# Inverse deviations on VectorE by threes, and output stores held to TensorE's count

## The edit

Tiles 6 to 35 get their inverse deviations on VectorE in groups of three, the last group's operations six to a step; tiles 36 to 38 start on ScalarE. GpSimd does no power past tile 5. Normalisation stands five steps behind from tile 12 on. The store of tile t from 14 on also waits until TensorE has finished the up product of tile t + 7 (at most of the last tile), and the fill behind the stores of tiles 0 to 13 and some scatters is three iotas of 128x4 in place of a memset of 128x408. VectorE's load of a weight offset moves to the end of its step.

```diff
@@ -100,7 +100,8 @@
         w2_parts = w2_sb[:, :].rearrange("p (e x) -> p e x", e=E)
         b1_rows = sb("b1_rows", [E * FC, P])
         minus_half = sb("minus_half", [P, 6])
-        apart = sb("apart", [P, 408])
+        APART = 3
+        apart = sb("apart", [P, APART, GT], I32)
         region = sb("region", [P, E])
         region_up = sb("region_up", [P, E])
 
@@ -358,24 +359,25 @@
         GA, GB = 4, 6
         NA, NB = [-((E * (P - 1) - g * GT * P) // P) for g in (GA, GB)]
         assert NA < XS < NB < NT and (NT - XS) * RW <= T * D and (NB - XS) * RW <= 2 * GT * D
-        BATCHES = [range(0, 6), range(29, 32), range(32, 34), range(34, 37)]
-        ROOTS = [range(t, t + 4) for t in range(6, 26, 4)] + [range(26, 29)]
+        BATCHES = [range(0, 6)]
+        ROOTS = [range(t, t + 3) for t in range(6, NT - 3, 3)]
         ROOT_OF = {t: n for n, tiles in enumerate(ROOTS) for t in tiles}
         ROOT_STEPS = 12
-        ROOT_FROM = {tiles[-1] + 1 + i: (n, 4 * i) for n, tiles in enumerate(ROOTS) for i in range(ROOT_STEPS // 4)}
-        ALONE = BATCHES[-1][-1] + 1
-        assert ALONE == NT - 2
+        ROOT_FROM = {tiles[-1] + 1 + i: (n, 4 * i, 4) for n, tiles in enumerate(ROOTS[:-1]) for i in range(3)}
+        ROOT_FROM |= {NT - 3: (len(ROOTS) - 1, 0, 6), NT - 2: (len(ROOTS) - 1, 6, 6)}
+        ALONE = NT - 3
+        assert ROOTS[-1][-1] == ALONE - 1
         LAST_OF = {tiles[-1]: j for j, tiles in enumerate(BATCHES)}
         BATCH_OF = {t: j for j, tiles in enumerate(BATCHES) for t in tiles}
-        LAST_ROWS = len(BATCHES[-1])
-        MOST_ROWS = max(len(tiles) for tiles in BATCHES)
-        NORMALISED_IN = {s: (s - 6,) for s in range(6, 28)}
-        NORMALISED_IN |= {28: (22, 23), 29: (24,), 30: (25,), 31: (26,), 32: (27, 28), 33: (29, 30), 34: (31,), 35: (32, 33)}
-        POWER_BEFORE = {27: 1, 30: 2, 34: 3}
-        assert MOST_ROWS <= 6
-        assert sorted(t for tiles in NORMALISED_IN.values() for t in tiles) == list(range(ALONE - LAST_ROWS))
+        NORMALISED_IN = {s: (s - 6,) for s in range(6, 17)}
+        NORMALISED_IN |= {17: (11, 12)}
+        NORMALISED_IN |= {s: (s - 5,) for s in range(18, 35)}
+        NORMALISED_IN |= {35: (30, 31), 36: (32,)}
+        assert sorted(t for tiles in NORMALISED_IN.values() for t in tiles) == list(range(ALONE - 3))
         assert all(BATCHES[BATCH_OF[t]][-1] <= s if t in BATCH_OF else ROOTS[ROOT_OF[t]][-1] + 3 <= s
                    for s, tiles in NORMALISED_IN.items() for t in tiles)
+        FILLED = 14
+        UP_BEFORE_STORE = [min(t + 8, NT) for t in range(NT)]
 
 
         def row_slot(t):
@@ -571,16 +573,19 @@
             kept = [0]
 
             def keep_apart():
-                reach(pool, apart_set, kept[0])
-                g_.memset(apart[:, :], 0.0).then_inc(apart_set, 1)
+                reach(pool, apart_set, APART * kept[0])
+                for i in range(APART):
+                    g_.iota(apart[:, i, :], pattern=[[1, GT]], base=0, channel_multiplier=0).then_inc(apart_set, 1)
                 kept[0] += 1
 
             def store(t):
+                if t >= FILLED:
+                    pool.wait_ge(hid_pre, UP_BEFORE_STORE[t])
                 pool.wait_ge(y_ready, t + 1)
                 g_.indirect_dma_start(out=out_rows, out_offset=bass.IndirectOffsetOnAxis(ap=row_slot(t)[:, D:D + 1].bitcast(I32), axis=0),
                                       in_=row_slot(t)[:, 0:D], in_offset=None, bounds_check=last_token,
                                       oob_is_err=False).then_inc(stored, 16)
-                if t < 10:
+                if t < FILLED:
                     keep_apart()
 
             def pair_sum(u):
@@ -614,8 +619,6 @@
             inverse_deviations(0)
             scatter(G - 1, range(GT))
             for t in range(NT):
-                if t in POWER_BEFORE:
-                    inverse_deviations(POWER_BEFORE[t])
                 store(t)
 
 
@@ -1037,7 +1040,7 @@
                 act.wait_ge(log3_ready, n + 1)
                 a_.activation(inv3[:, at], log3[:, at], ACT.Exp, bias=zero[:, :], scale=-0.5).then_inc(inv3_ready, 1)
 
-            inverse_deviation(0, (NT - 2,))
+            inverse_deviation(0, (NT - 3, NT - 2))
             inverse_deviation(1, (NT - 1,))
 
 
@@ -1387,11 +1390,11 @@
 
             def root_at(s, i):
                 if s in ROOT_FROM:
-                    n, j = ROOT_FROM[s]
-                    root(n, j + i)
+                    n, j, count = ROOT_FROM[s]
+                    if i < count:
+                        root(n, j + i)
 
             def tile_step(s):
-                weights_of(s + 2)
                 add_row(s)
                 root_at(s, 0)
                 add_bias(s + 1)
@@ -1403,6 +1406,9 @@
                 if s in LAST_OF:
                     add_row_epsilon(s)
                 normalise_tiles(s)
+                weights_of(s + 2)
+                root_at(s, 4)
+                root_at(s, 5)
 
             for s in range(G - 1):
                 group_step(s)
@@ -1611,7 +1617,7 @@
             offsets_of(rest)
             assert done[0] == TAB_C
             weights_of(10)
-            for s in range(9, ALONE):
+            for s in range(9, NT - 2):
                 tile_step(s)
 
             def root_first(n, tiles):
@@ -1636,21 +1642,25 @@
                 dve.wait_ge(root_step, 3 * n + 3)
                 v.tensor_scalar(row, row, mv3[:, t, 0:1], rstd3[:, t:t + 1], ALU.subtract, ALU.mult).then_inc(y_ready, 1)
 
-            last = BATCHES[-1]
             add_row(NT - 2)
-            normalise_tile(last[0])
+            root_at(NT - 2, 0)
             add_bias(NT - 1)
+            root_at(NT - 2, 1)
             row_statistics(NT - 2)
+            root_at(NT - 2, 2)
             row_moments(NT - 2)
-            normalise_tile(last[1])
-            normalise_tile(last[2])
+            for i in range(3, 6):
+                root_at(NT - 2, i)
+            for t in ROOTS[-1]:
+                normalise_tile(t)
             add_row(NT - 1)
             row_statistics(NT - 1)
             row_moments(NT - 1)
-            before_last, final = (NT - 2,), (NT - 1,)
+            before_last, final = (NT - 3, NT - 2), (NT - 1,)
             root_first(0, before_last)
             root_second(0, before_last)
             root_third(0, before_last)
+            normalise_alone(NT - 3, 0)
             normalise_alone(NT - 2, 0)
             root_first(1, final)
             root_second(1, final)
```

## The program it belongs to

```python
scores = jnp.einsum('bsh,he->bse', x, wr) + br
expert_id = jnp.argmax(scores, axis=-1)
h = jnp.einsum('bsh,ehf->ebsf', x, w1) + b1[:, None, None, :]
h = jax.nn.gelu(h, approximate=False)
y = jnp.einsum('ebsf,efh->ebsh', h, w2) + b2[:, None, None, :]
one_hot = jax.nn.one_hot(expert_id, E, dtype=x.dtype)
out = jnp.einsum('ebsh,bse->bsh', y, one_hot)
...
x = _layernorm(x + out)     # (x - mean) / sqrt(var + 1e-05), B 4, N 1024, D 128, E 8, F 512
```

## Where the time went without the edit

| | before |
|---|---|
| median of 3 runs | 224.43 us (222.28 to 225.69) |
| the profiled execution's time | 223.48 us |
| its span | 221.8 us |
| busy PE, DVE, ACT, POOL | 195.6, 160.2, 145.7, 128.6 us |
| PE's share of the chain that ended last | 70% |
| 39 output stores (L580) | 38.5 us busy |
| TensorE's granted clock, mean | 0.987 |

### Profiler output for the unedited kernel

How to read it: one execution, slowest core, us unless ns; L and a number is a source line. 1 busy time by engine, 2 the same in 40 slices (tenths; PEclk the granted TensorE clock), 3 DMA queues, 4 the chain that set the end, 5 groups by cost and what they waited for, 6 DMA issues and landing times.

```text
span 221.8 us, 6070 instructions
## 1 busy us (share of the span) xinstructions
PE 195.6 (88%) x1691; PEld 153.1 (69%) x1698; DVE 160.2 (72%) x628; ACT 145.7 (66%) x379; POOL 128.6 (58%) x175
## 2 busy tenths in 40 slices
PE   7689999999999999998878989898899999979620
PEld 2568888887764556454524979798699889978510
DVE  1677677786566999999999687686596576575271
ACT  3487788888757688768745669766566476654460
POOL 8425232532697016657645796889875535648755
PEclk9999999999999999999999999999999999999995
DMA  4899999999981000110136565874667667751000
GB/s 107 239 379 414 410 413 398 407 400 399 291 249 54 0 1 17 37 49 28 37 94 203 173 194 155 228 200 151 163 203 206 186 175 179 219 145 39 24 27 7
DMA packets 28417, 40.46 MB, mean 182 GB/s; under 512 B 3497, under 2 KB 18126, under 8 KB 28384
## 3 DMA queue, kind: packets, MB, share of 16 engines
q1 hardware_dynamic: 26112, 35.80, 50.4%
q0 software_dynamic: 2272, 4.27, 5.5%
HBM read 17.95 MB, written 22.56 MB: 183 GB/s over the span
## 4 chain that ended last, share of the span: by engine, by line
PE 70%; ACT 8%; issue 7%; DVE 5%; POOL 3%; DMA 2%; another core or an unknown queue 2%; ACTq 1%; SPq 0%; DVEq 0%
PE pair L319 20%; PE pair L825 12%; PE pair L838 9%; PE bank L672 6%; ACT qfeat L1001 4%; PE bank L838 3%; PE bank L752 3%; PE pair L775 3%; PE pair L752 3%; PE pair L818 3%; POOL out_dram L580 2%; PE pair L717 2%; PE bank L319 2%; PE bank L652 1%
## 5 line engine op out<-in xcount | busy, mean ns | idle before, releaser
L1001 ACT ACTIVATE qfeat<-pair,w_sb 128x128 f32<-128x128 f32 x156 | 44.6, 369 | 24.9 <-issue 7.6
L825 PE MATMUL pair<-xsT,w_slot 128*128 128x128 f32 x312 | 42.6, 280 | 2.1 <-issue 1.1
L825 PEld LDWEIGHTS pair<-xsT,w_slot 128*128 128x128 f32 x312 | 37.7, 191 | 5.2 <-issue 4.4
L552 POOL DMA_INDIRECT sorted_rows<-x,dest x32 | 32.0, 999 | 14.2 <-issue 6.4
L319 PE MATMUL pair<-wkv_part,xT_all 128*128 128x256 f32 x192 | 34.0, 321 | 3.2 <-DVE xT_all L1072 1.7
L580 POOL DMA_INDIRECT out_dram<-x_all x26 | 25.7, 989 | 17.6 <-DVE x_all L1376 12.4
L591 POOL TENSOR_TENSOR ksum<-kfeat 128x512 f32<-128x512 f32 x12 | 16.5, 1377 | 30.8 <-DVE kfeat L1089 30.8
L838 PE MATMUL pair<-w_sb,qfeat 128*128 x232 | 31.2, 278 | 3.1 <-ACT qfeat L1001 1.7
L319 PEld LDWEIGHTS pair<-wkv_part,xT_all 128*128 128x128 f32 x192 | 28.5, 188 | 6.7 <-issue 6.7
L838 PEld LDWEIGHTS pair<-w_sb,qfeat 128*128 128x128 f32 x232 | 28.2, 192 | 4.2 <-issue 4.2
L319 PE MATMUL pair<-xT_all,wq_part 128*128 128x512 f32 x72 | 24.2, 456 | 0.0
(11 more groups left out here) (203 smaller groups left out, 411.2 us busy)
## 6 DMA issues: line engine op xcount, KB each, us to landing
sorted_rows<-pad_rows SPq DMA_DIRECT2D x11, 1584.0 KB, 22.7
w_slot<-in_L_ffn_w_dram SPq DMA_DIRECT2D x39, 256.0 KB
x_all<-in_L_attn_x_dram SPq DMA_DIRECT2D x8, 256.0 KB, 4.7
w_sb<-in_L_ffn_w_dram SPq DMA_DIRECT2D x4, 512.0 KB, 13.8
x_all<-sorted_rows SPq DMA_DIRECT2D x26, 66.0 KB
xs<-sorted_rows SPq DMA_DIRECT2D x13, 66.0 KB
w_sb<-in_L_ffn_b_dram SPq DMA_DIRECT2D x1, 512.0 KB, 7.4
sorted_rows<-x,dest POOLq DMA_INDIRECT x32
```

The lines of the kernel that those rows point to most:

```text
L552: g_.indirect_dma_start(out=sorted_rows, out_offset=bass.IndirectOffsetOnAxis(ap=dest[:, ring, i:i + 1], axis=0), in_=x1[:, ring, i, :], i ...
L825: last = mm(h_bank[t % 2][:, k * P:(k + 1) * P], w1_slot[:, t % WB, k * P:(k + 1) * P], xsT[:, t % 2, :], start=True, stop=True)
L1001: a_.activation(hT[:, t % 2, k * P:(k + 1) * P], h_bank[t % 2][:, k * P:(k + 1) * P], ACT.Gelu, bias=w2_sb[:, bass.ds(w_at[t] + (FF + D + ...
```

## Timing with the edit

Run time went up by 1.3%.

Over ten runs each on one chip, the changed kernel takes 225.34 us (224.08 to 225.94) and the kernel before 223.0 us; the ratio is 1.0126, 95% interval 1.0087 to 1.0164. The change is slower by 1.3%. In what follows, "after" is the changed kernel. Its profiled execution has a span of 223.3 us against 221.8.

A forecast was written before the change was run, and what follows sets the result against it. TensorE was taken to bound the expert stage where it runs freely. Gains of 2.3, perhaps 0.7, 1.8 and 0.9 us against 1.3 us more made 4.4 us less: 220.0 us, between 217.0 and 224.3.

The forecast's parts named there:

- crowded stores make ScalarE and VectorE stand still: Expert stage, 190 to 206 us: GpSimd's stores 1.3 us apart, faster than tiles come, were taken as cause of the standstills.
- crowd only behind the last up product: Stores from 14 on, given TensorE's pace, were to come too close together only after the last up product.
- giving stores 14 on TensorE's pace: Before the last up product: 190 to 206 us gives back 2.3 us, earlier stretches perhaps another 0.7.
- fewer late gelus behind the last up product: After 206.86 us, where a down product waits 1.76 us for a late gelu: 1.8 us less.
- the power that goes: In the end's row of stores: GpSimd's power of 0.88 us is taken away, 0.9 us less.
- a longer row of stores: At the end: six stores instead of five follow the sum of tile 37, 1.3 us more.
- The way to the other side: Standstills come from elsewhere and stay; only the row of six held stores acts, 1.3 us later, about 225.7 us; no own chance.

## Afterwards

### Why the prediction was wrong

It forecast 220.0 us, faster by 2% against the 224.43 us then known, and the range 217.0 to 224.3. The changed kernel took 225.34 us, a ratio of 1.0126 to the kernel before on its chip (median 223.0 us): slower by 1.3%.

**The cause of the loss: the short fill.** Behind the early stores and some scatters the change puts three small iotas, 0.32 us, in place of a memset of 0.46 us. The early stores so start 1.49 us apart, not 1.60. In the trace of the changed kernel VectorE stands still up to 3.9 us at a time beside them and ScalarE up to 3.0 us, and TensorE, busy for 6.12 of 10 us from 150 to 160 us, then runs at a mean granted clock of 0.71 of its 2.4 GHz from 160 to 170 us: part of that stretch is at the lower level of 1.2 GHz. Eight tiles there take 25.4 us, before 20.3. On one chip, the memset put back with the rest of the change kept took 217.66 us, 0.9892 times the kernel before, and the new fill alone, in the kernel before, cost 1.48%. The changed kernel and the one with the memset put back differ in nothing but the fill, so the fill turned a gain of 1.1% into a loss of 1.3%. The step of 2.3% between them is from ratios that were measured apart; why it is larger than the 1.48%, whether by the four more stores that the change fills or otherwise, is not shown.

**It is the gap, not the iota, that makes standstills.** A memset cut to 0.32 us brought the same standstills and the same fallen clock (0.69), and a ratio of 1.0035 (0.9999 to 1.0072), on another chip than the 0.9892 with the long one. Eight iotas, stores 1.88 us apart, left TensorE without a gap for 30 us, until stores without a fill followed 1.3 us apart; there VectorE stood still 5.9 us. By ratio the short memset cost less than the three iotas (1.0035 against 1.0126). The two were measured apart, and whether the kind of fill has a small part in that, or the chip, is not shown.

**The step that failed.** The prediction held that crowded stores make ScalarE and VectorE stand still, which the runs bear out, and that after the change stores "crowd only behind the last up product". That overlooked stores 0 to 13. They are filled, not held, and their fill was part of the diff; the sum had no term for the stretch from 140 to 166 us. It measured 5.1 us, and the time ahead of it 1.0 us more. The trace then at hand would have warned: the stretch from 150 to 160 us of the kernel before, at a gap of 1.60 us, already had only 62 matmuls against some 90 at free pace. A fill at the edge was being shortened, and the prediction gave its duration no thought.

**The later stretch: the size came out, the cause is not shown.** About 3.0 us were forecast from giving stores 14 on TensorE's pace; from the up product of tile 16 to that of tile 38 the changed kernel took 3.3 us less (47.1 to 43.8). But without this hold the stretch ran at 1.9 us a tile too, with up products from 180 to 200 us without a gap. And the kernel before with the short fill alone, its later inverse deviations still made as powers on GpSimd and no store held, took 44.3 us there, 2.8 us less than without the short fill. So 2.8 us can go without the hold, without the new groups on VectorE and with the powers in place, in a run whose early tiles were late as well. With the old fill back and the early tiles on time the stretch took 44.8 us, 2.3 us less than before; which part of the change gives these was not tried apart. That the forecast size was met is partly luck. The prediction also read the stores of the kernel before from 190 to 206 us as 1.3 us apart; they were so in twos and threes, with gaps of 1.55 to 3.5 us between.

**The end: about right.** Forecast were 1.8 us less for fewer late gelus behind the last up product, 0.9 less for the power that goes, and 1.3 us more for a longer row of stores, 1.4 us less in all; from the last up product to the last store it took 1.23 us less (12.32 to 11.09). Here the hold seems to have its use: with the long memset and no hold, three stores 1.28 us apart came ahead of the last sums, VectorE stood still 2.46 us, and this part took 13.12 us, with the hold 11.15.

**The way to the other side.** The prediction gave 225.7 us if standstills did not come from crowded stores. The time came out near it for the opposite reason: they go with crowded stores, and more stores were crowded.

**What the engines wait for, and what stays open.** They wait for TensorE's signals. In the changed kernel the semaphores by which TensorE hands on its work were raised up to 6.0 us behind the modelled ends of its products in the crowded stretch; ScalarE's came within 0.01 us of theirs all the time, and TensorE's within 0.11 us from 190 to 210 us, where stores start 1.9 us apart. With eight iotas TensorE's longest lag was 0.45 us from 150 to 180 us and 6.87 us where the crowd had moved. Since the ends are modelled, the trace does not tell a late product from a late signal, and what holds either back beside closely issued indirect stores is not shown. The loading of instructions is not it: with eight iotas the queues for it moved nothing from 181.3 to 194.9 us, and VectorE stood still until 187.4 us.

The Trainium skill, "SBUF — State Buffer", section "Who interferes with whom", says of the ports to SBUF: "PE and ACT never wait on anyone." ScalarE's standstills here do not speak against that sentence: it waited for a semaphore, and no run shows a port at work. The Trainium skill's "TensorE: Matmul & The Clock Gate", section "Part 1: The HAM clock gate", has two levels of the clock and the lower as the one of an idle engine; the trace agrees, with an up product of 1.91 us behind the standstills and 1.06 us at full clock.

### What to carry to other kernels

A filler between indirect stores is a measured duration, not a formality: exchange it only for one as long, and look at the stretch where it acts. Where some transfers are paced and others are not, a gain in the paced stretch says nothing of the rest; name for every stretch what sets the gap. A pace slower than the work only moves the crowd to where the pace ends. And when engines seem to idle with their inputs there, look up when the semaphores were raised: a matmul's end in the profile is modelled, its signal can be later.

### What the runs showed of the hardware

- GpSimd's indirect stores of 128 rows take 0.97 to 1.10 us to issue. Issued 1.28 to 1.5 us apart, they went with standstills of ScalarE and VectorE of 1.8 to 5.9 us; at 1.60 us of at most 1.9 us, and at 1.88 us TensorE had no gap for 30 us.
- Beside closely issued indirect stores TensorE's semaphores are recorded as raised behind the modelled ends of its products: by at most 2.9 to 6.0 us, run by run, at gaps of 1.46 to 1.49 us, by 1.9 to 2.8 us at 1.60 us and by 0.45 us at 1.88 us. ScalarE's and GpSimd's stay within 0.01 us of theirs.
- Three iotas of 128x4 in place of a memset of 128x408, a gap shorter by 0.11 us (1.60 to 1.49), cost 1.5% in the kernel before.
- Three iotas of 128x4 take 0.32 us together, a memset of 128x232 as long and one of 128x408 0.47 us.
